# Four graph layers in a pipeline: pieces of the scores padded to 128, and every engine's program in a new order

## What was changed

The tiles of pieces get 128 columns (zero beyond the 24), and so the transposed pieces and the selecting matrices `chosen` have 128 rows. `chosen` is made on DVE from the identity and no longer by selections on POOL. The loops are gone: each engine's list is written out for all groups, in another order. Filling matmuls (`keep_clock_up`) stand at other places, and now also at the end. One ACT instruction stands ahead of the rest, and the weights of layer 0 load first. The code has a second set of buffers "S0" for layer 0, but its list of groups, `SIDE`, is empty: all groups of layer 0 use the one set. One iteration of POOL's list in the middle is shown of the written-out orders.

```diff
-        chosen_f = sb("chosen_f", [2 * NR, GB * D])
-        chosen = {t: sb(f"chosen_{t}", [2 * NR, GB * D], BF16) for t in (0, 1)}
+        chosen_rows = sb("chosen_rows", [P, 2 * GB])
+        chosen = {t: sb(f"chosen_{t}", [P, GB * D], BF16) for t in (0, 1)}
...
+        SIDE = ()
+        PIECED = ("L0", "L2", "S0")
...
-        pieces = {s: sb(f"pieces_{s}", [P, 2, GB, NP], BF16) for s in ("L0", "L2")}
-        piecesT = {s: sb(f"piecesT_{s}", [2 * NR, D], BF16) for s in ("L0", "L2")}
+        pieces = {s: sb(f"pieces_{s}", [P, D], BF16) for s in PIECED}
+        piecesT = {s: sb(f"piecesT_{s}", [P, D], BF16) for s in PIECED}
...
+        def of(s, g):
+
+            return "S0" if s == "L0" and g in SIDE else s
...
# POOL
-            nc.gpsimd.memset(chosen_f[:, :], 1.0)
+            for s in PIECED:
+                nc.gpsimd.memset(pieces[s][:, :], 0.0)
...
-            for t in (0, 1):
-                first = t * NR
...
-                nc.gpsimd.affine_select(out=chosen_f[:, :], in_=chosen_f[:, :], compare_op=ALU.is_ge,
-                                        fill=0.0, base=-first, pattern=[[-NP, GB], [0, D]],
-                                        channel_multiplier=1).then_inc(s_prep_pool, 1)
...
-            for i in range(7, NG):
-                new_lo(1, i - 6)
-                residual_and_bias(i - 1)
-                rsqrt("L3", i - 5)
-                gru_diff(3, i - 7)
-                rsqrt("L1", i - 2)
-                score_pieces_0(i - 1)
-                edges_in_place(i - 4)
-                open_lo(i - 5)
-                gru_diff(2, i - 6)
-                attention_mask("L1", i - 2)
-                score_pieces_2(i - 4)
-                new_lo(2, i - 6)
-                attention_mask("L0", i)
-                gru_diff(1, i - 5)
-                attention_mask("L2", i - 3)
-                rsqrt("L2", i - 3)
-                rsqrt("L0", i)
...
+            new_lo(1, 3)
+            residual_and_bias(8)
+            gru_diff(3, 2)
+            rsqrt("L3", 4)
+            rsqrt("L1", 7)
+            score_pieces_0(8)
+            open_lo(4)
+            gru_diff(2, 3)
+            attention_mask("L2", 5)
+            score_pieces_2(5)
+            attention_mask("L0", 9)
+            rsqrt("L0", 9)
+            new_lo(2, 3)
+            edges_in_place(5)
+            gru_diff(1, 4)
+            rsqrt("L2", 6)
+            attention_mask("L1", 8)
...
# ACT
-                (time_rows[:, :], time_w.partition_broadcast(P), s_w_time),
                 (w_aug["L0"][:, 0:D], l0_w, s_w_a),
                 (a_cols[:, :], l0_a.rearrange("(c p) o -> p (c o)", p=P), s_w_a),
+                (time_rows[:, :], time_w.partition_broadcast(P), s_w_time),
...
+            act.wait_ge(s_prep_pool, 2)
+            nc.scalar.activation(wait_rider[:, 1:2], minus_one[0:1, :], ACT.Relu)
...
-                nc.scalar.activation(piecesT[s][:, :], ps[s][0:2 * NR, W - D:W], ACT.Copy)\
+                nc.scalar.activation(piecesT[u][:, :], ps[u][:, W - D:W], ACT.Copy)\
...
# DVE
+            def prepare_chosen():
+
+                dve.wait_ge(s_prep_pool, 3)
+                nc.vector.tensor_reduce(chosen_rows[:, :],
+                                        ident[:, 0:2 * NR].rearrange("p (n q) -> p n q", q=NP),
+                                        AX.X, ALU.add).then_inc(chosen_done, 1)
+                dve.wait_ge(chosen_done, 1)
+                for t in (0, 1):
+                    nc.vector.tensor_copy(by_graph(chosen[t][:, :]),
+                                          chosen_rows[:, t * GB:(t + 1) * GB].unsqueeze(2)
+                                          .to_broadcast([P, GB, D])).then_inc(chosen_done, 1)
...
# TensorE
-                nc.tensor.matmul(ps[s][0:2 * NR, W - D:W],
-                                 pieces[s][:, :, :, :].rearrange("p t b q -> p (t b q)"),
+                nc.tensor.matmul(ps[u][:, W - D:W], pieces[u][:, :],
                                  unit_b[:, :], start=True, stop=True).then_inc(pieces_in_psum[s], 1)
...
-            keep_clock_up(12)
+            keep_clock_up(17, ps["L1"])
             open_layer("L0", 0)
             project("L0", 0, None)
+            keep_clock_up(11, ps["L1"])
             pieces_transposed("L0", 0)
             scores_0(0)
+            keep_clock_up(30, ps["L1"])
             mix_0(0)
...
             update_products(2, 15, (z_done[3], 14))
+            keep_clock_up(23, ps["L0"])
             new_state_transposed(2, 15, (ag_lo_done[2], 15))
...
+            keep_clock_up(20, ps["L0"])
             new_state_transposed(3, 15, (y_done, 14))
```

More of the change, by code:

```diff
@@ new lines, in _ @@
+            attention_mask("L1", 6)
+            new_lo(1, 2)
+            residual_and_bias(7)
+            gru_diff(3, 1)
+            rsqrt("L3", 3)
+            rsqrt("L1", 6)
+            score_pieces_0(7)
+            open_lo(3)
+            gru_diff(2, 2)
+            attention_mask("L2", 4)
+            score_pieces_2(4)
+            attention_mask("L0", 8)
+            rsqrt("L0", 8)
+            new_lo(2, 2)
+            edges_in_place(4)
+            gru_diff(1, 3)
+            rsqrt("L2", 5)
@@ new lines, in _ @@
+            attention_mask("L1", 9)
+            new_lo(1, 5)
+            residual_and_bias(10)
+            gru_diff(3, 4)
+            rsqrt("L3", 6)
+            rsqrt("L1", 9)
+            score_pieces_0(10)
+            open_lo(6)
+            gru_diff(2, 5)
+            attention_mask("L2", 7)
+            score_pieces_2(7)
+            attention_mask("L0", 11)
+            rsqrt("L0", 11)
+            new_lo(2, 5)
+            edges_in_place(7)
+            gru_diff(1, 6)
+            rsqrt("L2", 8)
@@ new lines, in _ @@
+            attention_mask("L1", 10)
+            new_lo(1, 6)
+            residual_and_bias(11)
+            gru_diff(3, 5)
+            rsqrt("L3", 7)
+            rsqrt("L1", 10)
+            score_pieces_0(11)
+            open_lo(7)
+            gru_diff(2, 6)
+            attention_mask("L2", 8)
+            score_pieces_2(8)
+            attention_mask("L0", 12)
+            rsqrt("L0", 12)
+            new_lo(2, 6)
+            edges_in_place(8)
+            gru_diff(1, 7)
+            rsqrt("L2", 9)
@@ new lines, in _ @@
+            attention_mask("L1", 11)
+            new_lo(1, 7)
+            residual_and_bias(12)
+            gru_diff(3, 6)
+            rsqrt("L3", 8)
+            rsqrt("L1", 11)
+            score_pieces_0(12)
+            open_lo(8)
+            gru_diff(2, 7)
+            attention_mask("L2", 9)
+            score_pieces_2(9)
+            attention_mask("L0", 13)
+            rsqrt("L0", 13)
+            new_lo(2, 7)
+            edges_in_place(9)
+            gru_diff(1, 8)
+            rsqrt("L2", 10)
@@ new lines, in _ @@
+            attention_mask("L1", 12)
+            new_lo(1, 8)
+            residual_and_bias(13)
+            gru_diff(3, 7)
+            rsqrt("L3", 9)
+            rsqrt("L1", 12)
+            score_pieces_0(13)
+            open_lo(9)
+            gru_diff(2, 8)
+            attention_mask("L2", 10)
+            score_pieces_2(10)
+            attention_mask("L0", 14)
+            rsqrt("L0", 14)
+            new_lo(2, 8)
+            edges_in_place(10)
+            gru_diff(1, 9)
+            rsqrt("L2", 11)
@@ new lines, in _ @@
+            attention_mask("L1", 13)
+            new_lo(1, 9)
+            residual_and_bias(14)
+            gru_diff(3, 8)
+            rsqrt("L3", 10)
+            rsqrt("L1", 13)
+            score_pieces_0(14)
+            open_lo(10)
+            gru_diff(2, 9)
+            attention_mask("L2", 11)
+            score_pieces_2(11)
+            attention_mask("L0", 15)
+            rsqrt("L0", 15)
+            new_lo(2, 9)
+            edges_in_place(11)
+            gru_diff(1, 10)
+            rsqrt("L2", 12)
@@ new lines, in _ @@
+            open_state(2)
+            open_state_hi(2)
+            sum_hi(1, 2)
+            copy_pieces("L0", 6)
+            candidate(2, 1)
+            relu_transposed("L2", 3)
+            update_gate(2, 1)
+            relu_part("L0", 6)
+            add_hidden_bias(1, 2)
+            copy_values(3)
+            layer_1_input(5)
+            exponentials("L0", 6)
+            reset_gate(1, 2)
+            new_hi(2, 1)
+            copy_pieces("L2", 3)
+            new_nodes(2, 1)
+            relation_transposed(5)
@@ new lines, in _ @@
+            candidate(1, 2)
+            relu_part("L2", 3)
+            sum_hi(3, 1)
+            update_gate(1, 2)
+            elu_negative(6)
+            elu_exp(6)
+            exponentials("L2", 3)
+            add_hidden_bias(3, 1)
+            relu_part("L1", 5)
+            reset_gate(3, 1)
+            copy_prob("L2", 3)
+            new_hi(1, 2)
+            new_nodes(1, 2)
+            candidate(3, 1)
+            exponentials("L1", 5)
+            relu_transposed("L0", 7)
+            sum_hi(2, 2)
@@ new lines, in _ @@
+            copy_prob("L1", 5)
```

(298 more changed lines are left out.)

1713 lines of the change are left out of this document (1177 added, 536 removed).

## What the kernel has to compute

```python
h = jnp.maximum(_layernorm(x, axis=-1), 0.0)
x = x + _L0_gnn_ref(h, adj, W, a, han_w, han_b)
...
def _L0_gnn_ref(x, adj, W, a, han_w, han_b):
    h = jnp.matmul(x, W)
    a1 = jnp.matmul(x, a[:D])
    a2 = jnp.matmul(x, a[D:])
    e = jax.nn.leaky_relu(a1 + jnp.swapaxes(a2, 1, 2), negative_slope=ALPHA)
    att = jnp.where(adj > 0, e, MASK_VAL)
    att = jax.nn.softmax(att, axis=1)
    h_prime = jnp.matmul(att, h)
    hid = jax.nn.elu(h_prime)
    return jnp.matmul(hid, han_w) + han_b
...
def _L3_gnn_ref(x, adj, weight, w_ih, w_hh, b_ih, b_hh):
    A = (adj != 0).astype(x.dtype)
    h = x
    for i in range(3):
        m = jnp.einsum('bnd,de->bne', h, weight[i])
        aggr = jnp.einsum('bst,bsd->btd', A, m)
        h = _gru_cell(aggr, h, w_ih, w_hh, b_ih, b_hh)
    return h
```

## Where the time went without the edit

| | |
|---|---|
| median of three runs | 557.91 us (556.4 to 558.19) |
| the profiled execution | 558.18 us, span 556.5 us |
| TensorE matmul busy | 509.0 us, 91% |
| DVE / ACT / POOL busy | 459.1 / 421.2 / 399.9 us |
| mean granted TensorE clock | 0.962 |

### One profiled run, no edit

One profiled execution on the slowest core, in us unless ns is written; L12 is line 12 of the kernel. 1 busy time (PEld: TensorE's weight loads), 2 busy tenths in 40 slices (PEclk: granted clock), 3 DMA queues, 4 the chain that ended last, 5 costly groups with the idle time before them and its releaser, 6 DMA issues.

```text
span 556.5 us, 10511 instructions
## 1 busy us (share of the span) xinstructions
PE 509.0 (91%) x3286; PEld 424.4 (76%) x3286; DVE 459.1 (82%) x1288; ACT 421.2 (76%) x1005; POOL 399.9 (72%) x468
## 2 busy tenths in 40 slices
PE   6578886899999999999999999999999989999965
PEld 6468775687878787878788888888797867877743
DVE  2553647998999999999999999999989888877633
ACT  1635575788888888888888979888898877877742
POOL 8344756688787888888888888888886684765330
PEclk9888787999999999999999999999999999999987
DMA  8970000000000000000000000000000000000001
GB/s 208 255 218 2 1 2 0 2 2 1 2 2 21 1 19 2 21 1 21 1 21 2 21 1 20 2 1 21 2 20 2 20 1 21 15 5 21 4 16 38
DMA packets 20636, 14.39 MB, mean 26 GB/s; under 512 B 2656, under 2 KB 17760, under 8 KB 20576
## 3 DMA queue, kind: packets, MB, share of 16 engines
q1 hardware_dynamic: 18656, 13.24, 8.6%
q10 hardware_dynamic: 1920, 0.40, 0.4%
HBM read 9.44 MB, written 4.19 MB: 25 GB/s over the span
## 4 chain that ended last, share of the span: by engine, by line
PE 62%; POOL 13%; ACT 9%; DVE 8%; issue 6%; POOLq 0%; DVEq 0%; ACTq 0%
PE ps_mix L1846 5%; PE ps_z L1852 4%; PE ps_mix L1705 4%; PE ps_row L1705 3%; PE ps_z L1854 3%; PE ps_z L1853 3%; PE ps_row L1807 3%; POOL diff L418 3%; PE ps_row L1821 3%; DVE xn_L L1161 3%; PE ps_row L1733 3%; PE ps_row L1831 3%; PE ps_row L1747 2%; PE ps_r L1852 2%; POOL rstd_L L403 2%
## 5 line engine op out<-in xcount | busy, mean ns | idle before, releaser
L1161 DVE SCALAR_TENSOR_TENSOR xn_L<-x_sb,stats_L,rstd_L 128x128 f32<-128x128 f32 x192 | 95.4, 557 | 9.0 <-PE ps_L L1814 6.1
L418 POOL TENSOR_TENSOR diff<-hTf,gate_r 128x512 f32<-128x512 f32 x48 | 66.5, 1386 | 37.1 <-ACT gate_r L766 36.8
L670 ACT ACTIVATE prob_L<-prob_L,negm_L 128x128 f32<-128x128 f32 x192 | 74.6, 395 | 4.9 <-DVE negm_L L1204 4.9
L403 POOL TENSOR_TENSOR rstd_L<-veps_L,minus_half 128x4 f32<-128x4 f32 x64 | 70.9, 1108 | 5.3
L423 POOL TENSOR_TENSOR hT_lo<-hTf,hT_hi 128x512 fp32r<-128x512 f32 x32 | 42.4, 1326 | 32.0 <-ACT hT_hi L772 31.9
L1149 DVE BATCH_NORM_STATS2 stats_L<-x_sb 128x6 f32<-128x256 f32 x128 | 48.4, 421 | 11.6 <-DMA x_sb<-in_x_dram 6.2
L446 POOL TENSOR_SCALAR mask_L<-adj_sb 128x512 bf16<-128x512 int32 x32 | 52.6, 1643 | 3.0 <-issue 2.2
L1846 PE MATMUL ps_mix<-adj_sb,hN 128*128 128x128 f32 x384 | 53.1, 282 | 0.9 <-ACT hN L778 0.8
L1846 PEld LDWEIGHTS ps_mix<-adj_sb,hN 128*128 128x128 f32 x384 | 48.7, 194 | 4.7 <-ACT hN L778 1.9
L1257 DVE SCALAR_TENSOR_TENSOR gate_r<-gate_r,hidden_n 128x512 f32<-128x512 f32 x48 | 35.7, 743 | 13.1 <-ACT gate_r L755 12.1
L400 POOL TENSOR_SCALAR veps_L<-stats_L 128x4 f32<-128x4 f32 x64 | 19.5, 305 | 36.6 <-DVE rinv_L L1216 17.8
(11 more groups left out here) (190 smaller groups left out, 1647.6 us busy)
## 6 DMA issues: line engine op xcount, KB each, us to landing
out_dram<-x_sb SPq DMA_DIRECT2D x16, 256.0 KB, 2.3
x_sb<-in_x_dram SPq DMA_DIRECT2D x1, 768.0 KB, 10.4
adj_sb<-in_adj_dram SPq DMA_DIRECT2D x1, 768.0 KB, 12.9
x_sb<-in_x_dram SPq DMA_DIRECT2D x2, 256.0 KB, 5.8
adj_sb<-in_adj_dram SPq DMA_DIRECT2D x2, 256.0 KB, 6.5
w_ih_sb<-in_L_gnn_w_ih_dram SPq DMA_DIRECT2D x1, 192.0 KB, 6.6
w_hh_sb<-in_L_gnn_w_hh_dram SPq DMA_DIRECT2D x1, 192.0 KB, 4.4
w_l_sb<-in_L_gnn_weight_dram SPq DMA_DIRECT2D x1, 192.0 KB, 4.2
```

The costliest lines, as they stand in the source:

```text
L403: nc.gpsimd.tensor_tensor(rstd[s][:, :], veps[s][:, :], minus_half[:, :], ALU.pow).then_inc(rstd_done[s], 1)
L418: nc.gpsimd.tensor_tensor(diff[k][:, :], hTf[k][:, :], gate_r[k][:, :], ALU.subtract).then_inc(diff_done[k], 1)
L670: last = nc.scalar.activation(part(prob[s], b), part(prob[s], b), ACT.Exp, bias=negm[s][:, b:b + 1], scale=-1.0, accum_out=psum_row[s][:, ...
L1161: last = nc.vector.scalar_tensor_tensor(part(xn[s], b), graph(x_sb, g, b), stats[s][:, b, 1:2], rstd[s][:, b:b + 1].to_broadcast([P, D]), ...
```

## Measured

The edit saved 5.6% of the run time.

The kernel after takes 526.52 us (median of four runs, 526.09 to 526.95), the kernel before 558.05 us beside it: a ratio of 0.9437, 95% interval 0.9412 to 0.9462. Its profiled execution has a span of 524.7 us against 556.5.

What follows compares the result with a forecast made beforehand. The prediction took TensorE to set the pace, with DVE close behind. From 557.9 us it took 17 for padding, 4 for a freed DVE, 6 at the start and 2 at the end: 529 us, range 515 to 544.

Steps and rivals of the forecast that it cites:

- Changing the shape costs TensorE 0.1 us: TensorE's layer 0 and 2 scores and pieces transposes: padding to 128 saves 1.3 us a group, 17 us over 13 groups.
- the forecast's way to a slower kernel: DVE waits for POOL, start's filling matmuls sit in the path, 0.15 us steps belong to mask matmul: 563 us; slower 0.05.
- DVE must follow: Steady part: the new order gives back much of DVE's 42 us of stretch, shrinking TensorE's small waits: 4 us more.
- DVE stands still while POOL works on two inputs: DVE's L1161 averages 594 ns, but 285 each after POOL's two-full-tile operation ended; about 137 carry some 42 us of stretch.
- The start gives 6 us, by the clock among other things: First 120 us: shorter POOL preparation, layer 0 weights first, early table, 72 more filling matmuls holding the clock: about 6 us.
- The end gives 1 to 2 us, by new filling matmuls: The kernel's end, where filling matmuls are new, gives 1 to 2 us.

## Looking back

### Why the prediction was right

The prediction was 529 us, from 515 to 544; the kernel took 526.52 us for 558.05. The main cause of the gain is a pair of limits at the same height, lifted together. In a step of the steady pipeline (one group of four graphs every 29.37 us), TensorE was busy for 29.0 and DVE for 28.8. Padding the pieces takes 1.4 us of shape changes off TensorE (the step of the new kernel is 29.22 us without the padding and 27.79 with it); the new orders take 3 us of standing still off DVE. With the orders and no padding the step is 29.22 us and the kernel takes 550.92. With the padding and the old orders the step is 29.36 us and the kernel takes 549.21. With both it is 27.79 us and 526.52. Alone they are worth 7 to 9 us each, and together 31.5. "The new orders" stands here for all of the change but the padding, the start's loads and filling matmuls included.

- **Changing the shape costs TensorE 0.1 us: right.** The forecast read the 0.15 us from a 24-row matmul to a 128-row one, against 0.06 between two of one shape, as the price of the change, and took 1.3 us for a group. After padding, all starts are 0.05 to 0.06 us apart, those of the mask matmul too, which the forecast's way to a slower kernel had suspected. The twelve matmuls of the layer 0 scores take 0.64 us for 1.49; with 24 rows put back in the new kernel, the 0.15 us are back. Layer 2's scores, from the mask matmul's start to the next product, went from 0.86 us (308.96 to 309.82) to 0.67 (288.48 to 289.15). The Trainium skill, TensorEngine Tiling (Array Packing), under Key Properties, says that switching the tiling mode drains the TensorE. It doesn't say that a plain matmul on 24 rows among those on 128 is such a switch; if it is, the traces agree, with 0.1 us a switch, but no run here shows a drain as the cause. No run here separates the rows of the score matmuls from the columns of the transpose.

- **DVE must follow: right, and it weighed more than the forecast gave it.** The forecast counted 17 us for the padding by itself and 4 us on top for a freed DVE. In truth the padding alone changed the steady step by nothing (29.36 for 29.37): the term is conditional. The chain of that kernel is 41% DVE and 23% TensorE, against 8% and 62% before. And a freed DVE by itself is worth 0.15 us a step (29.22 for 29.37): the 4 us were conditional too.

- **DVE stands still while POOL works on two inputs: right, and shown.** With the padding and the old orders, four normalising instructions took 3.54 us while POOL subtracted two full tiles and then two more; they take 1.14 alone. With three of POOL's subtractions in each group made one-input operations, of 1.5 to 1.6 us for 1.3 to 1.4, DVE's busy time in a step fell from 28.7 to 24.9 us, the step to 27.91 and the kernel to 536.07 us, with no list reordered. The new orders get the same by placement: that DVE instruction averages 398 ns for 594, and DVE's time in a step is 25.6 us. The Trainium skill, SBUF — State Buffer, in its summary of rules for kernel authors, says that of a DVE operation with two SBUF inputs and a GpSimd (POOL) operation that reads SBUF, the second to issue fully blocks until the first finishes. The traces agree for POOL's two large two-input operations. Its one-input operation reads SBUF too and cost the four DVE instructions only 0.34 us (1.48 for 1.14), with DVE's first instruction 0.1 us ahead of POOL's in both kernels. Nor does POOL's small two-input operation (the reciprocal root on 128x4, 1.01 us) stretch the four that run beside it in the new kernel (1.14 us). There the page and the measurements differ, and the measurements decide: neither operation of POOL blocks these for its whole length.

- **The start gives 6 us, by the clock among other things: the size was too small and one reason wrong.** By DVE's add that ends layer 0 of group 4 (at 113.3 us before, at 100.7 after) the kernel had gained 12.6 us. Without 133 filling matmuls of the start the clock was granted at 0.87 over the first 120 us, just as in the kernel before, and at 0.60 from 40 to 60 us; yet the kernel took only 1.8 us more (528.33). The padding alone gained 9.1 us by that point, and 7.5 when it is put on top of the orders (108.2 to 100.7); the orders alone gained 5.2. So the largest part of the start's gain is the padding's, which the forecast had counted only in the 13 groups of the steady part. With the padding alone the clock was also granted at 0.96 over the first 120 us, for 0.87, with not one more filling matmul; how the 9.1 us divide between shape changes and clock is open. What the earlier table load, the shorter preparation on POOL and the earlier weights gave was not tried.

- **The end gives 1 to 2 us, by new filling matmuls: the reason was wrong.** Without the 53 of the end the clock in the last 17 us fell to 0.70 and the time stayed at 526.53. From the add of group 14 to the end the gain was 6.7 us. The orders alone gave 4.4 of it and the padding alone 0.7. It lies in the step from the add of group 14 to that of group 15, where the loop of before went over into its written-out end: 38.6 us before, 32.8 with the orders alone, 38.3 with the padding alone, 31.3 with both.

That the whole came out within 3 us is partly luck, because these errors cancel: the steady part between group 4 and group 14 gave 12.4 us where 21 had been forecast for 13 steps (its mean step fell by 1.6 us from group 7 to 13, as forecast, but the step from group 4 to 5 grew from 29.1 to 30.1 us, that from 5 to 6 fell by only 0.7, and there are 10 steps, not 13), and the start and the end gave 19.3 where 8 had been forecast. The forecast's way to a slower kernel had DVE wait for POOL in the new orders, one microsecond a group. It didn't come: DVE's normalising operation waited 3.8 us in all for POOL's reciprocal roots over 330 us, for 0.8 before. But a loss by mixed orders is possible: with the old lists of DVE and POOL between the new ones of TensorE and ACT, all else as in the new kernel, the step was 32.33 us and the kernel took 560.38, with every engine idle for more than 3 us of the step.

### What to carry to other kernels

When two engines are both busy for nearly the whole step, price a saving on one of them as zero until the other's floor is known. Start from its busy time, and ask how much of it is an instruction stretched by another engine. Compare the same instruction's shortest and mean duration (285 and 594 ns here): the gap is time that can in part be had (the mean fell to 398 ns) by moving or replacing the neighbour's operation, with no work removed. And look at the distance between starts rather than at durations on TensorE: twelve matmuls of the same length took 1.49 us or 0.64 by their shapes alone. A low granted clock in a stretch where TensorE waits for others is worth little (1.8 us and 0 here).

### What the runs showed of the hardware that was not expected

- Small matmuls start 0.15 us apart where the rows change between 24 and 128, and 0.055 where they don't, at the full granted clock (2.4 GHz).
- POOL's one-input operation on a 128x512 tile takes longer than the two-input one (1.5 to 1.6 us for 1.3 to 1.4), but hardly holds up DVE's normalising instruction: its mean fell from 631 to 372 ns when three subtractions a group were replaced.
- DVE's tiny two-input operation (128x4) took 1048 ns on average from 150 to 400 us in the old orders, where it fell under POOL's subtraction of two full tiles in every step, and 261 ns in the new ones; in the first groups it took 160 ns.
- A granted clock of 0.60 for 20 us, and of 0.70 for the last 17, moved the whole by 1.8 us and by nothing.
